# Attention on eight cores: which operand of the value product is stationary, where the values are made, and how the bias rows are fetched

### Which function is being tuned?

```python
xn = _layernorm(x);  x = x + linear_attention(xn) + conditional_ffn(xn)      # layer 0
xn = _layernorm(x)                                                           # layer 1
q, k, v = heads(xn @ Wq + bq), heads(xn @ Wk + bk), heads(xn @ Wv + bv)      # 16 heads of 64
scores = jnp.einsum('bhid,bhjd->bhij', q, k) / sqrt(64)
bias = rel_emb[:, pos[:, None] - pos[None, :] + (L - 1)]                     # one row of 4095 per head
attn = jax.nn.softmax(scores + bias[None], axis=-1)
out = jnp.einsum('bhij,bhjd->bhid', attn, v)
# shared expert (hidden 2048) and 4 of 16 routed experts (hidden 256) per token
x = x + out + shared(xn) + routed(xn)
```

### Which lines change?

The exponentials become the stationary operand of the value products: eight matmuls per step, each with a 128 x 128 piece of the exponentials and 65 moving columns of values, where there were two matmuls of 512 columns. The output has the queries on partitions, so the copy and the transposes are gone, and VectorE scales it straight from PSUM. The values are made per head pair: those of the first pair ahead of the steps, those of the next pair between the steps (`vals`, 128 matmuls of 128 columns in 64 steps, 32 of these for each group of 16 steps). The bias rows, no longer reversed, are fetched by indirect transfers that GpSimd starts, one of 128 rows per head. The exponentials have six buffers in place of four, the sorting of tokens into tiles starts at step 288 in place of 368, three in place of six shared units (16 matmuls each) stand ahead of the first expert tile, and the weight gathers of the first tiles are issued earlier.

```diff
+    w["erow"] = (np.arange(H)[None, :] * NREL + 127 - np.arange(128)[:, None]).astype(np.int32)
...
-    v1 = bv_(96, NT * H * VW).rearrange("p (t w) -> p t w", t=NT)
+    vb = [bv_(96 + 4.125 * i, NT * 2 * VW).rearrange("p (t w) -> p t w", t=NT) for i in range(2)]
...
-    attn = [bv_(176 + 2 * i, 1024) for i in range(4)]
-    osb = [bv_(184 + 2 * i, 1024) for i in range(2)]
...
-    NS = 6
+    NS = 3
...
-            for h2 in range(2):
-                e.dma_start(out=est[hp % 2][:, h2, :],
-                            in_=bass.AP(ea.tensor, (2 * hp + h2) * NREL, [[1, 128], [1, EW]])).then_inc(es_ld[hp % 2], 16)
...
+        ea = erel_d.ap()
+
+        def bias(hp):
+            for h2 in range(2):
+                e.indirect_dma_start(out=est[hp % 2][:, h2, :], out_offset=None,
+                                     in_=ea.rearrange("(n o) -> n o", o=1),
+                                     in_offset=bass.IndirectOffsetOnAxis(ap=erow[:, 2 * hp + h2:2 * hp + h2 + 1], axis=0)
+                                     ).then_inc(es_ld[hp % 2], 16)
+
...
+        e.wait_ge(p_o, 32)
+        bias(0)
+        e.wait_ge(p_ff, 32)
+        bias(1)
...
+            e.wait_ge(p_v1, 4 * hp - 3)
+            e.dma_start(out=wvp[hp % 2], in_=wv1_r[hp]).then_inc(wv1_ld, 16)
...
+                if i == 0 and hp >= 2:
+                    e.wait_ge(d_bm, 64 * (hp - 1))
+                    bias(hp)
...
+            if t == 10:
+                e.wait_ge(d_bm, 64 * 7)
+                e.wait_ge(a_ex, 64 * 7)
+                shared_w(0)
+            if t == 11:
+                gu_gather(0)
+            if t == 12:
+                dn_gather(0)
+                shared_w(1)
+            if t == 13:
+                gu_gather(1)
+
...
-    RSTEP = 16 * 11 + 12
-    OSTEP = 368
-    XSTEP = OSTEP + 8 * NT + 7
+    UNITS = (("v", 0), ("v", 1), ("v", 2), ("k", 0), ("k", 1), ("k", 2), ("k", 3), ("k", 4), ("k", 5),
+             ("v", 3), ("k", 6), ("k", 7))
+    RSTEP = 16 * 9 + 12
+    OSTEP = 288
+    OHS = [OSTEP + 16 * t for t in range(10)] + [448 + 8 * t for t in range(6)]
+    XSTEP = OHS[15] + 12
+    FILL_V = (5, 3, 3, 1, 3, 1, 3, 5, 5, 3, 0, 0, 0, 0, 0, 0)
+    FILL_K = (0, 1, 1, 2, 1, 2, 1, 0)
 
...
-        def v1u(n):
-            t, hf = n // 2, n % 2
+        def unit(n):
             if n == 0:
                 e.wait_ge(wv1_ld, 16)
                 e.wait_ge(d_mk, 2 * NT)
                 e.wait_ge(d_nm, 3 * NT)
                 e.wait_ge(a_kv, 2 * (NT - 1))
             if n >= 4:
-                e.wait_ge(d_v1, n - 3)
-            e.wait_ge(g_xb, 2 * t + 2)
-            for ci in range(8):
-                k = e.matmul(bank(n % 4), xnT[:, ci, t * 128:(t + 1) * 128], wv1[:, ci, hf * 512:(hf + 1) * 512],
-                             start=(ci == 0), stop=(ci == 7))
-            k.then_inc(p_v1, 1)
+                what, g = UNITS[n - 4]
+                e.wait_ge(d_v1 if what == "v" else d_kq, g + 1)
+            what, g = UNITS[n]
+            if what == "v":
+                e.wait_ge(g_xb, 8 * g + 8)
+                for j in range(4):
+                    for ci in range(8):
+                        t = 4 * g + j
+                        k = e.matmul(bank(n % 4)[:, j * 128:(j + 1) * 128], xnT[:, ci, t * 128:(t + 1) * 128], wv00[:, ci, :],
+                                     start=(ci == 0), stop=(ci == 7))
+                k.then_inc(p_v1, 1)
+            else:
+                tb = g // 2
+                if g == 0:
+                    e.wait_ge(wk_ld[0], 16)
+                if g == 1:
+                    e.wait_ge(wq_ld[0], 16)
+                e.wait_ge(g_xb, 8 * tb + 8)
+                for ci in range(8):
+                    k = e.matmul(bank(n % 4), (wq00 if g % 2 else wk00)[:, ci, :], xnT[:, ci, tb * 512:(tb + 1) * 512],
+                                 start=(ci == 0), stop=(ci == 7))
+                k.then_inc(p_kq, 1)
 
...
-        v1u(0)
-        v1u(1)
+        unit(0)
+        unit(1)
         lgt(NT - 3)
         att(NT - 1)
-        v1u(2)
+        unit(2)
         out(NT - 1, 0)
-        v1u(3)
+        unit(3)
         xtr(NT - 2, 0)
         out(NT - 1, 1)
-        v1u(4)
+        unit(4)
         xtr(NT - 2, 1)
-        v1u(5)
+        unit(5)
         lg(NT - 2)
-        for n in range(6, 12):
-            v1u(n)
+        unit(6)
         lgt(NT - 2)
+        unit(7)
+        unit(8)
         xtr(NT - 1, 0)
-        v1u(12)
         xtr(NT - 1, 1)
-        v1u(13)
         lg(NT - 1)
-        for n in range(14, 17):
-            v1u(n)
+        unit(9)
+        unit(10)
+        unit(11)
         lgt(NT - 1)
-        for n in range(17, 32):
-            v1u(n)
 
...
+        def vals(hp, g):
+            if g == 0:
+                e.wait_ge(wv1_ld, 16 * (hp + 1))
+            e.wait_ge(d_v1, 4 * hp + g)
+            for j in range(32):
+                t, ci = 4 * g + j // 8, j % 8
+                k = e.matmul(bank(7)[:, (t % 4) * 128:(t % 4 + 1) * 128], xnT[:, ci, t * 128:(t + 1) * 128], wvp[hp % 2][:, ci, :],
+                             start=(ci == 0), stop=(ci == 7))
+                if j < 31:
+                    yield
+            k.then_inc(p_v1, 1)
             yield
 
...
         def av(s):
             hp, w, kc = s // 64, s // 16, s % 16
             e.wait_ge(d_bm, s + 1)
-            if kc == 0 and w:
-                e.wait_ge(d_oe, w)
-            for h2 in range(2):
-                hd = 2 * hp + h2
-                k = e.matmul(bank(4 + h2)[0:65], v1[:, kc, hd * VW:hd * VW + 65], attn[s % 4][:, h2 * 512:(h2 + 1) * 512],
-                             start=(kc == 0), stop=(kc == 15))
-            k.then_inc(p_av, 1)
-
-        def ot(w):
-            e.wait_ge(d_oe, w + 1)
+            if kc == 0:
+                if w:
+                    e.wait_ge(d_ot, w)
+                e.wait_ge(d_v1, 4 * (hp + 1))
             for h2 in range(2):
                 for q in range(4):
-                    o = (q * 2 + h2) * VW
-                    k = e.transpose(bankb(7)[:, o:o + 65], osb[w % 2][0:65, h2 * 512 + q * 128:h2 * 512 + (q + 1) * 128],
-                                    ident_bf[0:65, 0:65])
-            k.then_inc(p_ot, 1)
-
...
-        e.wait_ge(d_lg, NT)
-        e.wait_ge(g_xb, 32)
-        for i in range(8):
-            for _ in kq(0, i):
-                pass
-        e.wait_ge(d_v1, 32)
...
+                    fill_v = vals(hp + 1, b)
+                for _ in range(FILL_V[q]):
+                    next(fill_v)
+                if q % 8 == 0:
+                    fill_k = kq(hp + 1, 2 * b + q // 8)
+                for _ in range(FILL_K[q % 8]):
+                    next(fill_k)
...
-            if s >= 4:
-                e.wait_ge(p_av, s - 3)
-            e.activation(attn[s % 4], ps[:, (s % 2) * 1024:(s % 2) * 1024 + 1024], AF.Exp).then_inc(a_ex, 1)
+            if s >= 6:
+                e.wait_ge(p_av, s - 5)
+            e.activation(attn[s % 6], ps[:, (s % 2) * 1024:(s % 2) * 1024 + 1024], AF.Exp).then_inc(a_ex, 1)
...
+    def v_evac(e, hp, g, b):
+        e.wait_ge(p_v1, 4 * hp + g + 1)
+        if g == 0:
+            e.wait_ge(bv1_ld, 16 * (hp + 1))
+            if hp >= 2:
+                e.wait_ge(p_av, 64 * (hp - 1))
+        o = vb[hp % 2][:, 4 * g:4 * g + 4, :].rearrange("p t (h w) -> p (t h) w", w=VW)[:, :, 0:64]
+        e.tensor_tensor(o.rearrange("p (t h) w -> p t h w", h=2), bank(b).rearrange("p (t h w) -> p t h w", t=4, h=2),
+                        bc(bvp.rearrange("p (h w) -> p h w", h=2), 1, 4), ALU.add).then_inc(d_v1, 1)
+
...
-        def o_ev(w):
+        def o_scale(w):
+            o = ps[:, 2048:3072].rearrange("p (h x) -> p h x", h=2)[:, :, 0:4 * VW].rearrange("p h (q w) -> p h q w", w=VW)
+            rc = rec8[:, (w % 2) * 8:(w % 2) * 8 + 8].rearrange("p (h q) -> p h q", h=2)
             e.wait_ge(p_av, 16 * w + 16)
-            if w >= 2:
-                e.wait_ge(p_ot, w - 1)
-            av2 = ps[0:65, 2048:3072].rearrange("p (h q) -> p h q", h=2)
-            e.tensor_copy(osb[w % 2][0:65].rearrange("p (h q) -> p h q", h=2), rev3(av2)).then_inc(d_oe, 1)
-
-        def o_norm(w):
+            d(e.reciprocal(rc, o[:, :, :, 64]))
+            prev()
+            if w:
+                e.wait_ge(d_ya, w)
+            for h2 in range(2):
+                i = e.tensor_tensor(otmp.rearrange("p (q h w) -> p h q w", q=4, h=2)[:, h2], o[:, h2, :, 0:64],
+                                    bc(rc[:, h2, :], 2, 64), ALU.mult)
+                if h2 == 0:
+                    d(i)
+            i.then_inc(d_ot, 1)
+
+        def o_add(w):
             hp, qb = w // 4, w % 4
-            o = bankb(7)[:, 0:8 * VW].rearrange("p (j w) -> p j w", w=VW)
-            rc = rec8[:, (w % 2) * 8:(w % 2) * 8 + 8]
-            tm = otmp
-            e.wait_ge(p_ot, w + 1)
-            d(e.reciprocal(rc, o[:, :, 64]))
             prev()
```

(147 more changed lines are left out.)

139 lines of the change are left out of this document (55 added, 84 removed).

### What does the profiler show before the change?

The page is one execution under the profiler, slowest core; times in us unless marked ns, Lnnn a source line. Parts: engine busy times, 40 slices in busy tenths (PEclk is TensorE's granted clock), DMA queues, the critical chain, the costliest instruction groups (busy, mean ns, idle before and its releaser), DMA issues.

```text
span 1880.8 us, 31110 instructions; the slowest of 8 cores (1826.4 to 1880.8 us)
## 1 busy us (share of the span) xinstructions
PE 1659.5 (88%) x9536; PEld 733.9 (39%) x9536; DVE 1133.3 (60%) x2044; ACT 869.4 (46%) x1032; POOL 534.4 (28%) x593
## 2 busy tenths in 40 slices
PE   1789967888899999999999798799999999998488
PEld 0334434554443333333333232244444444443133
DVE  3875075666634898888988698534333443342577
ACT  2335423443312888888888688523233332331000
POOL 2210023444300000001000112235455555543533
PEclk9999988999999999999999899999999999999689
DMA  8322612235425655454454204654686666556755
GB/s 211 77 46 40 98 33 81 86 95 118 97 68 168 132 112 94 77 108 73 103 104 68 66 1 96 221 148 131 177 196 162 173 163 154 134 157 176 227 184 185
DMA packets 120124, 227.49 MB, mean 121 GB/s; under 512 B 45280, under 2 KB 62048, under 8 KB 117536
## 3 DMA queue, kind: packets, MB, share of 16 engines
q0 software_dynamic: 86528, 125.40, 33.7%
q1 hardware_dynamic: 33440, 100.11, 15.3%
HBM read 328.56 MB, written 75.90 MB: 215 GB/s over the span
## 4 chain that ended last, share of the span: by engine, by line
PE 58%; DVE 10%; issue 10%; ACT 9%; DMA 7%; POOL 4%; another core or an unknown queue 1%; DVEq 1%; ACTq 0%; SPq 0%; POOLq 0%
PE ps L1046 11%; ACT arena L1263 8%; PE ps L926 8%; PE ps L1013 7%; PE ps L672 5%; PE ps L1079 5%; PE ps L915 4%; PE ps L901 4%; PE ps L1032 3%; PE ps L827 3%; DMA arena<-x 2%; DMA arena<-xn_d,arena 2%; DVE arena L1605 2%; PE ps L1004 2%; DMA arena<-WvT 2%
## 5 line engine op out<-in xcount | busy, mean ns | idle before, releaser
L1263 ACT ACTIVATE arena<-ps 128x1024 bf16<-128x1024 f32 x512 | 509.7, 1025 | 86.0 <-PE ps L915 55.9
L1651 DVE TENSOR_TENSOR arena<-arena 128x1024 bf16<-128x1024 bf16 x512 | 348.3, 687 | 73.7 <-ACT arena L1263 71.4
L926 PE MATMUL ps<-arena 128*65 128x512 bf16 x1024 | 311.6, 391 | 17.0 <-DVE arena L1605 11.8
L1046 PE MATMUL ps<-arena 128*128 128x512 bf16 x1024 | 233.1, 381 | 7.6 <-DVE arena L1705 6.0
L915 PE MATMUL ps<-arena 64*128 64x512 bf16 x1024 | 200.2, 387 | 12.3 <-DVE arena L1597 9.5
L901 PE MATMUL ps<-arena 128*128 128x512 bf16 x512 | 171.3, 381 | 8.8 <-DMA arena<-Wk 8.8
L1013 PE MATMUL ps<-arena 128*128 128x512 bf16 x648 | 154.6, 382 | 10.0 <-ACT arena L1152 7.4
L1079 PE MATMUL ps<-arena 128*128 128x512 bf16 x512 | 125.9, 404 | 33.0 <-issue 31.2
L1046 PEld LDWEIGHTS ps<-arena 128*128 128x128 bf16 x1024 | 100.1, 98 | 130.4 <-issue 12.2
L1158 ACT ACTIVATE arena<-ps 128x256 bf16<-128x256 f32 x81 | 31.1, 384 | 230.1 <-PE ps L1013 214.5
L1723 DVE CAST arena<-ps 128x1024 bf16<-128x1024 f32 x81 | 99.2, 1225 | 56.5 <-PE ps L1032 34.9
(11 more groups left out here) (197 smaller groups left out, 2267.5 us busy)
## 6 DMA issues: line engine op xcount, KB each, us to landing
rows_d<-arena SPq DMA_DIRECT2D x81, 256.0 KB
arena<-x SPq DMA_DIRECT2D x32, 512.0 KB, 4.2
wgu_d<-wexp POOLq DMA_DIRECT2D x32, 512.0 KB, 5.4
arena<-erel_d SPq DMA_DIRECT2D x16, 992.0 KB, 7.1
x_d<-arena SPq DMA_DIRECT2D x16, 512.0 KB, 3.4
arena<-x_d SPq DMA_DIRECT2D x16, 512.0 KB, 8.5
wdn_d<-wexp POOLq DMA_DIRECT2D x16, 512.0 KB, 5.5
yp_d<-arena SPq DMA_DIRECT2D x16, 512.0 KB, 4.0
```

The lines of the kernel that those rows point to most:

```text
L926: k = e.matmul(bank(4 + h2)[0:65], v1[:, kc, hd * VW:hd * VW + 65], attn[s % 4][:, h2 * 512:(h2 + 1) * 512], start=(kc == 0), stop=(kc == 15))
L1046: m = e.matmul(bank(which), w[:, ci, (k % 2) * 128:(k % 2 + 1) * 128], xnT[:, ci, tb * 512:(tb + 1) * 512], start=(ci == 0), stop=(ci == 7))
L1263: e.activation(attn[s % 4], ps[:, (s % 2) * 1024:(s % 2) * 1024 + 1024], AF.Exp).then_inc(a_ex, 1)
L1651: e.tensor_tensor(av_, av_, est[hp % 2][:, :, f0:f0 + 512], ALU.mult).then_inc(d_bm, 1)
```

### What were the times without the change?

| | |
|---|---|
| median of 3 runs | 1883.26 us (1879.19 to 2025.94) |
| the profiled execution: time / span of its slowest core | 1882.34 us / 1880.8 us |
| spans of the cores | 1826.4 to 1880.8 us |
| granted TensorE clock, mean of each core | 0.972 to 0.981 |
| PE busy / PEld busy | 1659.5 us (88%) / 733.9 us (39%) |
| DVE busy | 1133.3 us (60%) |
| ACT busy | 869.4 us (46%) |
| POOL busy | 534.4 us (28%) |
| from 900 to 1000 us (steps): PE, DVE, ACT busy | 96.28, 87.95, 87.21 us |
| from 560 to 580 us (values): PE, DVE, ACT busy | 20.00, 7.61, 1.70 us |

### What was predicted before the run?

The prediction took TensorE and ScalarE to bound the attention steps jointly. Savings of 43 us in the steps, 46 us ahead of them and 6 us from earlier index and gathers made 95 us: 1788 us, range 1752 to 1828 us.

### Did it help?

Run time went down by 3.6%.

The changed kernel takes 0.9635 of the time of the kernel before (95% interval 0.9579 to 0.9691), about 68 us less: 1800.1 and 1816.4 us, where before took 1877.9 to 1883.3 us.

What follows compares the result with a forecast made beforehand.

Steps and rivals of the forecast that it cites:

- the price of the short matmuls: Attention steps, TensorE: eight value matmuls of 65 columns cost 0.24 us per step, against 0.46 us for the two value products.
- The strongest counter: Attention steps: short matmuls at weight-load pace, 1.63 us per step unhidden; 1937 us at half that excess; slower by over 2%: 0.04.
- The value fills of 128 columns: Attention steps, TensorE: two value fills per step take about 0.11 us.
- the time ahead of the steps: Before the attention steps: value projection falls from 58 to 7 us, up to 51 us go, 46 us taken.
- The 5 us that the forecast held back: Ahead of the steps: 46 us taken of up to 51, for the previous layer's end and possibly bias and weight loads.
- the bias and weight loads as a risk: Ahead of the steps: these loads may show for some us, allowed for in taking 46 us of up to 51.
- 1.07 us per step: Attention steps: ScalarE's 1.00 us sets the pace, uneven fills and hand-overs keep some idle time; before 1.154 us.
- 43 us for all: All 512 attention steps: 0.085 us saved in each, 43 us together.
- TensorE's sum of 0.98 us: Attention steps: scores 0.32, value products 0.24, projection 0.31 and value fills 0.11 us per step, below ScalarE's 1.00 us.
- the forecast's allowance of 0.07 us: Attention steps: idle time kept by uneven fills and hand-overs, between ScalarE's 1.00 us and the 1.07 us taken.
- forecast 6 us: Behind the steps: earlier index and gathers may give 6 us; three fewer shared units before the expert tiles only move work.

### Why was the prediction right in sum and wrong in its steps?

The forecast was 95 us less, and the kernel became about 68 us faster. The direction and the order of size were right; the split was not. Stage times here are of core 4.

**The main cause.** The swap of operands makes the kernel faster, and the move of the values adds nothing net. With the operands swapped and all values still made ahead of the steps, the kernel took 1799.3 and 1802.8 us on a chip where the kernel before took 1862.7 to 1883.6 us, which is the whole gain: the 512 steps took 534.5 us in place of 593.8 us. With the values between the steps and the swap undone (four buffers of exponentials), it took 1891.1 us there, and with the swap 1810.9 and 1816.2 us. A block of 16 steps that begins no head pair took 20.8 us without the swap and 17.5 us with it (medians over the cores), 0.21 us per step, which is what the value products became shorter by (0.46 to 0.25 us). The swap is not quite all of these 59 us in the steps: 9.1 us of them are one wait of ScalarE in the kernel before, for key weights that GpSimd had issued late behind its sorting work, and that wait is gone with the changed schedule. The bias fetch and the order of the sorting were not undone by themselves.

**Right: the price of the short matmuls.** The forecast put eight matmuls of 65 columns, each with a new stationary operand, at 0.24 us from two such matmuls of another layer, against 0.46 us for the two long ones. The trace shows 0.25 us. The strongest counter, that short matmuls run at the pace of their weight loads of 0.1 us, is refuted: the records of the loads have a mean of 98 ns, but the loads overlap, and 31 ns pass from one short matmul to the next. The value fills of 128 columns also came as forecast, 0.055 us each. The Trainium skill, page "TensorE: Matmul & The Clock Gate", section "Back-to-back issue gap", gives about 81 ns per matmul of 128 columns in a sustained stream with weight loads; here 32 of them took 1.96 us, about 56 ns each once the last has its 0.22 us, so the trace does not agree, and the measurement decides.

**Right: the time ahead of the steps.** Forecast 46 us less, measured 54.3 us. The values there fell from 58 to 7.6 us of TensorE, and the first exponential came earlier by all of that and 3.6 us more, at 546.5 in place of 600.8 us. The 5 us that the forecast held back for the end of the previous layer and for loads did not show here; the loads showed behind the first two exponentials.

**Wrong: the first steps.** The forecast named the bias and weight loads as a risk and gave them some us within its 46. It did not ask what else was in flight 54 us earlier. The fills of the first pair need the weights of the second at once; these took 23.7 to 40.4 us to land beside 8.4 MB of accumulator rows and 4 MB of bias rows, and TensorE, in order, held the scores back. The first 64 steps went from 72.1 to 102.7 us, a loss of 30.6 us. It is shown to be the order of the loads: with the weights and the 64 KB bias row of the values issued ahead of the accumulator rows, the first 64 steps took 1.27 us each in place of 1.60, and some 9 us of the loss stayed. With the weights alone put ahead, the wait only moved to that row.

**Wrong: 1.07 us per step.** The other 448 steps took 1.10 us each (before 1.16), a gain of 30 us where the forecast had 43 us for all; and 9.1 us of the 30 are the late key weights of the kernel before, which were no term of it. TensorE's sum of 0.98 us held where neither engine waited: nine steps at 800 us took 8.88 us. But that sum leaves ScalarE's 1.00 us no slack, and the forecast's allowance of 0.07 us for uneven fills and hand-overs was too small. Without value fills 1.04 us per step was reached, so the fills cost some 0.06 us of each, though only 0.11 us of TensorE's time. About half of that lies at the starts of the head pairs: their first 16 steps took 18.2 to 22.7 us, depending on the core, and 16.3 to 17.1 us without value fills. The fills there need weights issued only about 7 us ahead, and TensorE waited for them (5.6 us in four places on core 4). In the other blocks of 16 steps they cost 0.7 us (17.5 and 16.8 us). The likely reason, which no run shows, is that the fills come in lumps: with the scores only one step ahead, a step whose TensorE work exceeds ScalarE's time is a loss that a light step can't give back. The longest step is another matter. At the turn of a query block, 1.93 us on average, the first value product waits 0.57 us for the scaling of the old output, then come two products and three fills; without value fills that step still takes 1.9 us. Scaling one step earlier made a turn 0.25 us shorter, some 8 us in all.

**The sum.** On that core 54.3 us were gained ahead of the steps, 30.3 us in the later steps and 7.6 us behind them (forecast 6 us), and 30.6 us lost in the first steps: 61.7 us. That the total (0.9635 x 1881 = 1813 us) lies inside the forecast's range of 1752 to 1828 us is partly luck, as the term for the steps was 43 us and came out at zero, and that with the help of the 9 us wait of the kernel before, which was no term of the forecast.

**Open.** The 7.6 us behind the steps are less than what cores differ by (634.9 to 651.8 us before and 630.0 to 639.1 us after, on four cores), and were not taken apart into earlier gathers and fewer shared units ahead of the first tile. The indirect fetch of the bias rows was not tried against a direct one.

### What carries over to other kernels?

When the output of a product is narrow and the stationary operand changes anyway, make the wide operand stationary and move the narrow one: time on TensorE goes by the moving columns, 8 x 65 in place of 2 x 512 here, and the transposes of the output go too. Work moved from ahead of a loop into its gaps pays only if the loop has real slack at each step, not on average; this loop had none left, and the 54 us gained ahead of it were lost inside it. Whoever lets a loop start earlier must look at which transfers are then in flight, and order them by when an in-order engine first needs them, the smallest ones too.

### What did the runs show of the hardware?

While TensorE waited for the weights its granted clock fell to 0.50, the lower of its two levels (1.2 GHz), and came back only after it worked again. Changed kernel, stretches of core 4 (busy us of PE, PEld, DVE, ACT, POOL with counts, then the granted clock, DMA share and GB/s):

```profile
540.00:546.00 6.00, 3.12 (x16) 1.15 (x14) 1.59 (x3) 2.54 (x3) 3.51 (x4) 0.92 1.03 336
546.00:567.00 21.00, 0.00 (x0) 0.00 (x0) 1.38 (x2) 2.38 (x3) 0.09 (x1) 0.50 1.04 283
567.00:580.00 13.00, 1.67 (x10) 0.80 (x10) 0.69 (x1) 1.02 (x1) 0.00 (x0) 0.50 1.09 309
580.00:590.00 10.00, 8.57 (x84) 4.04 (x84) 3.42 (x5) 5.41 (x6) 0.00 (x0) 0.70 0.41 64
590.00:610.00 20.00, 19.41 (x254) 10.03 (x251) 18.56 (x42) 18.81 (x20) 1.61 (x3) 1.00 0.52 81
```

The DMA engines were busy throughout, at 283 to 309 GB/s, so nothing was lost to their being idle; a transfer of 64 KB took 22.3 us to land in that stretch because of what stood ahead of it, and 5.3 us when it was issued ahead of the accumulator rows.
